# Single-pass transposes, linear attention between projections, late keys on VectorE and first loads by halves in a Perceiver block

### What does this kernel compute?

```python
# 1. cross attention; one key head and one value head serve all 16 query heads
qh = (layernorm(x) @ w_q) per head
k, v = split(ctx @ w_kv)                       # 8192 x 32 each
x = x + softmax(qh k^T / sqrt(32)) v, heads joined, @ w_concat
# 2. linear attention, q, k, v from layernorm(x) @ w_qkv + b_qkv
q, k = elu(q) + 1, elu(k) + 1
state = k^T v                                  # per head 32 x 32
x = x + (q state / (q . sum(k) + 1e-8)) @ w_proj + b_proj
# 3. experts: 8, the best 2 of each token, weighted by softmax
y_e = (silu(h @ Wu_e) * (h @ Wv_e)) @ Wo_e     # h = layernorm(x)
x = x + sum over the chosen e of w_e y_e
```

### Which lines change?

- All transposes of data read F32R words. A second set of names (`words`, `later_words`) is laid over the same memory.
- The state products use four PSUM banks, not two. Four attention tiles run ahead of the projections, and the other four between them; the splits of the expert weights on ACT and VectorE come later.
- The low parts of the second half of the second batch's keys are made in one instruction on VectorE, not in two on GpSimd.
- The first two context blocks are loaded by halves, ahead of `wkv`, and transposed half by half; the first product with `wkv` comes before the third block's transposes.

```diff
             def load_group(g):
                 load(ctx_ring[:, g % 4], ctx_dram[g], ctx_loaded[g % 4])
-            load_group(0)
+            for n in range(4):
+                g, tiles = n // 2, slice(2 * (n % 2), 2 * (n % 2) + 2)
+                load(ctx_ring[:, g, tiles], ctx_dram[g][:, tiles], s[f"first_loaded{n}"])
             load(wkv[:], w_kv.rearrange("(c p) n -> p c n", p=P), wkv_loaded)
-            for g in range(1, 4):
+            for g in range(2, 4):
                 load_group(g)
...
                 nc.gpsimd.tensor_copy(key_high[:, cols], keys).then_inc(s["late_key_hi"], 1)
                 pool.wait_ge(s["late_key_hi"], part + 1)
-                nc.gpsimd.tensor_tensor(key_low[:, cols], keys, key_high[:, cols], ALU.subtract).then_inc(s["late_key_lo"], 1)
-                pool.wait_ge(s["late_key_lo"], part + 1)
+                if part < 2:
+                    nc.gpsimd.tensor_tensor(key_low[:, cols], keys, key_high[:, cols], ALU.subtract).then_inc(s["late_key_lo"], 1)
+                    pool.wait_ge(s["late_key_lo"], part + 1)
...
-            linear_high(0)
-            linear_high(1)
-            for t in (2, 3, 4):
+            for t in range(TT - 2):
                 linear_high(t)
-                expert_high(t - 2)
-            linear_high(5)
             batch_std(2, 0)
             normalize_tile(2, 0)
             normalize_tile(2, 1)
             linear_high(6)
+            expert_high(0)
             normalize_tile(2, 2)
+            linear_high(7)
             normalize_tile(2, 3)
-            linear_high(7)
-            expert_high(3)
+            expert_high(1)
             tokens_above(2, 0)
+            expert_high(2)
             batch_std(2, 1)
...
             sigmoid(1)
+            expert_high(3)
...
             nc.vector.scalar_tensor_tensor(low, q, qpow[:, 1:2], high, ALU.mult, ALU.subtract).then_inc(s["late_q_ready"], 1)
+            dve.wait_ge(s["late_key_hi"], 4)
+            dve.wait_ge(s["last_scaled"], 1)
+            rest = slice(M // 4, M // 2)
+            nc.vector.tensor_tensor(key_low[:, rest], kv[1][:, PB // 2:].rearrange("p i n -> p (i n)"), key_high[:, rest],
+                                    ALU.subtract).then_inc(s["late_key_rest"], 1)
...
-                ps = psum[:, i % 2, :]
+                ps = psum[:, q_banks[i % 4], :]
...
-            for t in range(TT):
-                if t == TT - 1:
-                    split_linear(0)
+            def linear_heads(t):
                 dve.wait_ge(s["la_mm"], t + 1)
...
-            for t in range(TT):
-                if t:
-                    split_linear(t)
-                    add_projection(t - 1)
-                    dve.wait_ge(s["proj_added"], t)
...
-                if 2 <= t <= 3:
-                    split_expert(t - 2)
...
+            for t in range(LT):
+                linear_heads(t)
+                if t >= 2:
+                    split_linear(t - 2)
+            for t in range(TT - 1):
+                add_projection(t)
+                dve.wait_ge(s["proj_added"], t + 1)
+                if t == LT - 1:
+                    link(statistics(t))
+                    batch_statistics(2, 0)
+                else:
+                    statistics(t)
+                if t + LT < TT:
+                    linear_heads(t + LT)
+                if t + 2 < TT:
+                    split_linear(t + 2)
+                if t == LT - 1:
                     batch_middle(2, 0)
                 if t == LT + 1:
-                    split_expert(2)
+                    split_expert(0)
             tokens_below(2, 0)
...
             batch_middle(2, 1)
+            split_expert(1)
             tokens_below(2, 1)
...
-                if i % 2 == 1 and 3 <= (i + 5) // 2 < E:
-                    split_expert((i + 5) // 2)
+                if i % 2 == 1 and (i + 3) // 2 < E:
+                    split_expert((i + 3) // 2)
...
+            def turn(dst, src):
+                return nc.tensor.transpose(dst.bitcast(F32R), src, ident_r[:])
...
-                        last = nc.tensor.transpose(psum[:, tokens_banks[k, b][c], t * P:(t + 1) * P],
-                                                   normed[k, b][:, t, c * P:(c + 1) * P], ident[:])
+                        last = turn(psum[:, tokens_banks[k, b][c], t * P:(t + 1) * P],
+                                    normed_words[k, b][:, t, c * P:(c + 1) * P])
...
             for pair in range(PB - 1):
-                transpose_context(pair + 1, 0)
+                if pair:
+                    transpose_context(pair + 1, 0)
                 multiply_context(pair)
+                if pair == 0:
+                    transpose_context(pair + 1, 0)
                 transpose_context(pair + 1, 1)
...
-                if i >= 2:
-                    pe.wait_ge(s["state_done"], i - 1)
+                if i >= 4:
+                    pe.wait_ge(s["state_done"], i - 3)
...
-            pe.wait_ge(s["state_done"], 2 * DC)
...
-            for t in range(TT):
+            def attend_linear(t):
+                if t < 3:
+                    pe.wait_ge(s["state_done"], (DC, DC + 2, 2 * DC)[t])
...
-                if t >= TT - 2:
-                    turn_linear(t - (TT - 2))
+            for t in range(LT):
+                attend_linear(t)
+                if t >= 2:
+                    turn_linear(t - 2)
...
-            for t in range(2, TT):
-                project(t - 2)
-                turn_linear(t)
+            for t in range(TT - 2):
+                project(t)
+                if t + LT < TT:
+                    attend_linear(t + LT)
+                turn_linear(t + 2)
```

More of the change, by code:

```diff
@@ L123, in perceiver_block @@
         with ExitStack() as same:
-            ring_words = parts_of_arena("ring_words", {64: 32}, same)[64][:].rearrange("p (g t d) -> p g t d", g=4, t=4)
+            words = parts_of_arena("words", {0: 16, 16: 16, 40: 8, 64: 32, 144.25: 16}, same)
+        with ExitStack() as same:
+            later_words = parts_of_arena("later_words", {72: 8, 113: 8, 144: 16}, same)
         late_parts = parts_of_arena("late_parts", {0: 8, 8: 8, 16: 8, 24: 8, 32: 8, 40: 8, 48: 8, 56: 16, 72: 8, 80: 8, 88: 8,
@@ L222, in perceiver_block @@
         wo_hi = [chunks(late_parts[k], E // 2) for k in (112, 120)]
+        ring_words = words[64][:].rearrange("p (g t d) -> p g t d", g=4, t=4)
+        x_words = words[0][:].rearrange("p (t d) -> p t d", t=TT)
+        kv_words = [words[k][:].rearrange("p (i n) -> p i n", i=PB) for k in (16, 144.25)]
+        heads_words = [words[40][:].rearrange("p (t d) -> p t d", t=LT), ring_words[:, 0]]
+        la_words = later_words[144][:].rearrange("p (t d) -> p t d", t=TT)
+        normed_words = {(1, 0): later_words[113][:].rearrange("p (t d) -> p t d", t=LT),
+                        (1, 1): later_words[72][:].rearrange("p (t d) -> p t d", t=LT),
+                        (2, 0): la_words[:, 0:LT], (2, 1): la_words[:, LT:TT]}
         normed = {(1, 0): region(113, [LT, D]), (1, 1): region(72, [LT, D]),
@@ L256, in perceiver_block @@
         q_banks = (0, 1, 6, 7)
-        names = """x_loaded0 x_loaded1 wq_loaded0 wq_loaded1 wkv_loaded ctx_loaded0 ctx_loaded1 ctx_loaded2 ctx_loaded3 consts_ready
+        linear_banks = (2, 0)
+        names = """first_loaded0 first_loaded1 first_loaded2 first_loaded3 x_loaded0 x_loaded1 wq_loaded0 wq_loaded1 wkv_loaded ctx_loaded0 ctx_loaded1 ctx_loaded2 ctx_loaded3 consts_ready
             dve_link root_table_loaded exp_table_loaded bn_done std_done xn_ready middle_ready normalized
             ctx_tp turned_act turned_dve kv_mm kv_copied stat_done ext_ready kv_scaled last_scaled key_hi key_lo late_key_hi late_key_lo keys_loaded0 keys_loaded1 unit_rows units_loaded
-            x_tp x_high x_split q_mm q_copied q_pos q_neg powers_ready q_hi q_ready late_q_hi late_q_ready qparts_loaded0 qparts_loaded1 wc_loaded
+            x_tp x_high x_split q_mm q_copied q_pos q_neg powers_ready q_hi q_ready late_q_hi late_key_rest late_q_ready qparts_loaded0 qparts_loaded1 wc_loaded
             box_mm box_hi_ready box_ready box_read box_loaded0 box_loaded1 gap_ready gap_count flag_ready
@@ L319, in perceiver_block @@
             (last_split if j else last_whole)[b, h] = g
-        LATE_PARTS = 4
         X_FIRST = FIRST_KEPT * (DH + 1) // D
@@ L408, in _ @@
             sp.wait_ge(s["late_key_hi"], 4)
-            sp.wait_ge(s["late_key_lo"], 4)
+            sp.wait_ge(s["late_key_lo"], 2)
+            sp.wait_ge(s["late_key_rest"], 1)
             for blk in range(2):
@@ L703, in copy_sums @@
                 if (b, h) == (0, 0):
-                    act.wait_ge(s["late_key_lo"], LATE_PARTS)
+                    act.wait_ge(s["late_key_lo"], 2)
+                    act.wait_ge(s["late_key_rest"], 1)
                     act.wait_ge(s["keys_loaded1"], 16 * 6)
@@ L1321, in split_linear @@
                     .then_inc(s["la_split"], 1)
-            for t in range(TT):
-                if t == TT - 1:
```

(65 more changed lines are left out.)

### What did one profiled run look like?

One profiled execution on the slowest core, in us unless ns is written; L12 is line 12 of the kernel. 1 busy time (PEld: TensorE's weight loads), 2 busy tenths in 40 slices (PEclk: granted clock), 3 DMA queues, 4 the chain that ended last, 5 costly groups with the idle time before them and its releaser, 6 DMA issues.

```text
span 1491.7 us, 43052 instructions
## 1 busy us (share of the span) xinstructions
PE 1466.5 (98%) x19476; PEld 990.4 (66%) x19476; DVE 1338.5 (90%) x1068; ACT 1142.4 (77%) x1360; POOL 38.9 (3%) x50
## 2 busy tenths in 40 slices
PE   8999899999999999999999999999999999999998
PEld 5575466666666666666666666666666678877787
DVE  3867999999999999999999999999999986685666
ACT  3456799999999999999999999999999954144211
POOL 1010400000000000000000000000000000000000
PEclk8999899999999999999999999999999999999999
DMA  9848230000000000003000000000000030230001
GB/s 352 301 142 240 59 81 2 2 2 2 2 2 2 2 2 2 2 2 108 2 2 2 2 2 2 2 2 2 2 2 2 2 106 1 60 111 0 0 1 57
DMA packets 39052, 62.53 MB, mean 42 GB/s; under 512 B 3346, under 2 KB 14674, under 8 KB 38482
## 3 DMA queue, kind: packets, MB, share of 16 engines
q1 hardware_dynamic: 38868, 59.76, 12.4%
HBM read 51.27 MB, written 2.10 MB: 36 GB/s over the span
## 4 chain that ended last, share of the span: by engine, by line
PE 87%; DVE 9%; ACT 2%; issue 1%; DMA 1%; PEldq 0%; SPq 0%; DVEq 0%; PEld 0%; ACTq 0%
PE psum L1672 29%; PE psum L1721 28%; PE psum L1466 11%; PE psum L1690 7%; PE psum L1507 4%; DVE arena L1175 3%; PE psum L1495 3%; DVE late_parts L928 1%; PE psum L1887 1%; PE psum L1889 1%; PE psum L1888 1%; ACT arena L698 1%; DVE bn L894 1%; DMA arena<-in_ctx_dram 1%; ACT arena L553 0%
## 5 line engine op out<-in xcount | busy, mean ns | idle before, releaser
L1175 DVE TENSOR_TENSOR arena<-arena 128x2048 bf16<-128x2048 f32 (+1 forms) x456 | 1010.8, 2287 | 9.1 <-ACT arena L698 8.8
L698 ACT ACTIVATE arena<-psum 128x1024 f32<-128x1024 f32 x1024 | 960.8, 1033 | 58.8 <-PE psum L1672 58.6
L1721 PEld LDWEIGHTS psum<-arena 128*128 128x128 bf16 x14560 | 566.2, 98 | 217.6 <-DVE arena L1175 5.2
L1672 PE MATMUL psum<-arena 98*128 98x512 f16 x2048 | 614.2, 381 | 4.5 <-ACT arena L698 3.0
L1721 PE MATMUL psum<-arena 128*128 128x65 f16 x14560 | 593.6, 193 | 0.3 <-DVE arena L1175 0.3
L1466 PE MATMUL psum<-late_parts 128*128 128x512 f32 x864 | 204.4, 392 | 2.4 <-DVE late_parts L928 2.4
L1672 PEld LDWEIGHTS psum<-arena 98*128 98x128 f16 x2048 | 130.8, 98 | 108.0 <-ACT arena L698 101.4
L1466 PEld LDWEIGHTS psum<-late_parts 128*128 128x128 f32 x864 | 160.6, 188 | 37.3 <-DVE late_parts L928 2.1
L1690 PE MATMUL psum<-arena,resid 128*33 128x512 f32 x448 | 118.8, 609 | 0.0
L944 DVE COPY arena<-psum 128x1024 f32<-128x1024 f32 x32 | 39.1, 1222 | 49.1 <-PE psum L1495 49.0
L864 ACT ACTIVATE arena<-psum 128x512 f32<-128x512 f32 x16 | 9.6, 598 | 89.5 <-PE psum L1466 89.4
(11 more groups left out here) (190 smaller groups left out, 667.5 us busy)
## 6 DMA issues: line engine op xcount, KB each, us to landing
arena<-in_ctx_dram SPq DMA_DIRECT2D x32, 1024.0 KB, 7.9
arena<-in_L_attn_w_qkv_dram SPq DMA_DIRECT2D x3, 1024.0 KB, 9.6
resid<-in_x_dram SPq DMA_DIRECT2D x4, 512.0 KB, 8.7
arena<-arena SPq DMA_DIRECT2D x8, 256.0 KB, 3.9
arena<-in_L_ffn_Wu_dram SPq DMA_DIRECT2D x8, 256.0 KB, 5.2
arena<-in_L_ffn_Wv_dram SPq DMA_DIRECT2D x8, 256.0 KB, 5.3
arena<-in_L_ffn_Wo_dram SPq DMA_DIRECT2D x2, 1024.0 KB, 8.9
out_dram<-resid SPq DMA_DIRECT2D x8, 256.0 KB, 2.2
```

The source lines that it names most:

```text
L698: nc.scalar.activation(place_of(g), psum[:, sl:sl + 2, :].rearrange("p a n -> p (a n)"), ACT.Exp, scale=SCALE).then_inc(s["exp_done"], 1)
L1175: nc.vector.tensor_tensor(prob_lo[:, first - 1:first - 1 + size].rearrange("p a n -> p (a n)"), both, hi, ALU.subtract).then_inc(s["lo_rea ...
L1672: last = nc.tensor.matmul(psum[:, 2 * (g % 2) + a, :], kparts[0:3 * DH + 2, first:first + P], qparts[0:3 * DH + 2, b * H + h, :], start=Tr ...
L1721: mm = nc.tensor.matmul(psum[:, 4 + n % 2, t * OC:(t + 1) * OC], lhs, v, start=first and a == 0 and t == 0 and part == 0, stop=False, skip ...
```

### What were the times without the change?

| what | before |
|---|---|
| median of 3 runs | 1491.64 us (1491.29 to 1492.26) |
| the profiled execution: time, span | 1493.75 us, 1491.7 us |
| PE busy, granted clock | 1466.5 us (98%), 0.991 |
| VectorE (DVE) busy | 1338.5 us (90%) |
| ScalarE (ACT) busy | 1142.4 us (77%) |
| GpSimd (POOL) busy | 38.9 us (3%) |
| `L1175`, low parts of probabilities, 456 on DVE | 1010.8 us, 2287 ns each |
| `L698`, exponentials, 1024 on ACT | 960.8 us, 1033 ns each |
| chain that ended last | PE 87%, DVE 9%, ACT 2%, issue 1%, DMA 1% |

### Did it help?

The edit saved 0.52% of the run time.

The changed kernel takes 1484.02 us (median of 6, 1483.70 to 1485.32) beside 1491.47 us of the kernel before on the same chip: ratio 0.9948, 95% interval 0.9938 to 0.9958, so 7.5 us faster, between 6.3 and 9.2.

What follows compares the result with a forecast made beforehand. PE and VectorE run at the same pace in the unchanged main loop, so only its two ends can pay. Transposes 2.5 and 1 us, linear attention 5, start 1, late keys 0: 9.5, kept as 9, for 1483 us, between 1478 and 1488.5.

Steps and rivals of the forecast that it cites:

- Linear attention: Behind the main loop: four state banks and four attention tiles ahead of the projections end the last projection 5 us earlier.
- fall where VectorE waits: In the linear attention: the expert splits pushed later fall where VectorE waits; no separate size given.
- Transposes: 224 transposes made single-pass, 27 ns each: 2.5 us ahead of the main loop and 1 us from the rest.
- mostly on PE's path: Ahead of the main loop: the 96 changed transposes there are mostly on PE's path, worth 2.5 us.
- Behind the loop: The changed transposes other than the 96 ahead of the loop, among work that VectorE limits: 1 us.
- Start: At the kernel's start: the first key product moves up by 2 us, of which 1 us stays.
- The forecast's reason: At the start: the first key product no longer waits behind the third turned block, but that block's turn still comes.
- Late keys: Ahead of VectorE's first low part: an added 2.3 us pass, offset by a shorter 4.10 us instruction, 0 us in sum.
- The feared way to the slower side: Loop entered 2.3 us late, projections waiting about 4 us more, start limited by loads: 1493 us; slower by over 0.2%: 0.03.

### Why was the prediction right in its size and wrong in one term?

**The main cause.** The kernel is 7.5 us faster (1491.47 to 1484.02 us) mostly because in the linear attention the projections no longer stand behind all eight attention tiles. With that part of the change alone the kernel took 1485.82 us beside 1491.82 us, and the stretch from the first state product to the first expert output fell from 77.4 to 72.1 us; in the changed kernel it is 71.9 us. It has two pieces. Four PSUM banks for the states in place of two, alone, took 1.5 us off that stretch in the one trace taken (77.4 to 75.9 us). The other 3.8 us are by difference the four attention tiles moved between the projections, together with the later splits of the expert weights; no kernel held the moved tiles alone. Splitting the expert weights later, alone, gained nothing: 0.7 us was lost there, as VectorE waited 1.70 us for ScalarE's parts and PE 2.07 us for VectorE.

**Linear attention: forecast 5 us, measured 5.3 us alone.** The forecast had the first projection 13.5 us behind the first state product (13.0 measured, 20.4 before), PE setting the pace from there, and the last projection's end at 43.5 us. With the linear part alone it came at 43.3 us, in the changed kernel at 42.4 us, and before at 48.7 us; in both new kernels the first five projections follow each other every 4.0 to 4.1 us without a wait in the records. One step missed. The forecast let the later splits of the expert weights fall where VectorE waits. For the second one that is so. The first takes 1.9 us of VectorE just ahead of the tokens' low parts, and PE waits for these 0.40 us with the linear part alone and 1.02 us in the changed kernel. There 6.3 us had been gained at the end of the last projection, and 5.6 us were left at the first expert output.

**Transposes: forecast 3.5 us. This is the step that failed.** The price of 27 ns each was right for a long run of them: sixteen now last 1.48 us in the timeline, 1.91 us before. The failed step was "mostly on PE's path", with 2.5 us for the 96 transposes ahead of the main loop. With the single-pass transposes alone the kernel took 1490.64 us beside 1491.82 us, ratio 0.9991 with 1 inside its interval. Of the 96, the 32 of the tokens paid nothing: the stretch that holds them takes 46.90 us with either kind, as PE then waits 0.63 us and 0.29 us for VectorE. The 64 of the values paid 0.8 us between the first query product and the first score product. The last sixteen of them paid nothing, as they now run at half clock and take 2.33 us where they took 2.24 us.

Even the 0.8 us was gone when the loop ended, 1127.2 us behind the first query product in both kernels. What took it is not fully shown. The granted clock fell from 1.0 to 0.5 (2.4 to 1.2 GHz) near 162 us, ahead of the loop, where before it fell near 169 us, behind the first score product, and in both it was back near 179 us. At half clock the first four score products took 1.86 us, not 1.02 us. Both traces with the new transposes have the early fall, and none of the six with the old ones. But the kernel that only split the expert weights later lost as much in an unchanged loop (1032.4 us from the first score product, 1031.5 us before), with 3.4 us of half clock and a wait of PE for VectorE of 2.05 us. The Trainium skill, "TensorE: Matmul & The Clock Gate", section "What's actually happening", says that the gate follows how busy PE has been lately. The trace agrees with that only in part: PE was busy for 1.04 us of the 2 us ahead of the early fall and for 1.09 us of the 2 us ahead of the later one, but in the kernel before also for only 0.90 us between 162 and 164 us, and there the clock stayed at 1.00. So why the fall came earlier stays open.

Behind the loop, where 1 us was forecast, the transposes alone gained 0.5 us from the first state product on. Beside the reordered attention they ended the last projection 0.9 us earlier (42.4 us, not 43.3 us), and all but 0.3 us of it went into PE's longer wait for the tokens' low parts.

**Start: forecast 1 us, measured 1.1 us.** With only the new loads and order of the start, the kernel took 1490.81 us beside 1491.82 us. The second key product starts at 22.0 us in the two traces with the new start, and at 23.1 us in the mean of six with the old one, which lie between 22.45 and 23.82 us. The gain is thus 1.1 us give or take the spread of the old starts. The forecast's reason held: the first key product moves up by 3.3 us (14.48 to 11.21 us; 2 us were forecast), but the third block's transposes still follow, and the product itself is slower, 6.43 us where it took 5.74 us.

**Late keys: forecast 0 us.** With only the low parts of the second batch's late keys moved from GpSimd to VectorE, the kernel took 1490.82 us beside 1491.82 us, ratio 0.9995 (0.9986 to 1.0005), and its trace shows no gain, so a difference of 1 us between such medians shows nothing. VectorE's instruction of 4.10 us beside GpSimd shrank to 3.00 us, and the added pass took 2.28 us, so the low parts of the probabilities started 1.1 us later. The forecast left out what came next: the first two low parts had also been held up by GpSimd, for 3.12 us and 4.09 us, and now take 2.28 us each. VectorE was then ahead, and waited 1.12 us for exponentials. The Trainium skill, "SBUF — State Buffer", section "SBUF: two separate sides", says that a GpSimd instruction that reads SBUF and an instruction of VectorE with two SBUF inputs exclude each other. The trace agrees: three VectorE passes of 128x2048 beside GpSimd took 4.10, 3.12 and 4.09 us, and each ended about 2.15 us behind the end of a GpSimd instruction.

**The sum.** The parts that were shown are 5.6 us in the linear stretch, transposes included, and 1.1 us at the start: 6.7 us. The median moved 7.5 us, with an interval of 6.3 to 9.2 us. The two spans differ by 8.3 us. Most of the rest is 1.5 us between the second key product and the first query product, where the trace of before has 3.4 us of half clock (a mean of 0.83 over 10 us). Four other kernels with the same code there did not have it, and one other had. How often it strikes the timed executions of either kernel stays open, and with it 0.8 us of the median. The forecast of 9 us thus held 3.2 us that never came, for transposes that paid 0.3 us. That the result still lay 1.5 us from it is partly luck: 0.8 us of the measured difference belongs to no part of the change that the traces show.

**The feared way to the slower side** had a saturated loop entered late, projections waiting on VectorE and a start limited by loads. None of it came: the loop became 0.7 us longer, and PE waited for VectorE 0.67 us ahead of the projections and 1.02 us behind them.

### What carries over to other kernels?

When one engine must pass all tiles before the next stage starts, let half of them through, and put the rest between the next stage's products: here that was worth 3.8 us, beside 1.5 us for the removal of a PSUM wait. Price each helper that must move for it, as PE waited 1.02 us for the low parts behind a split of 1.9 us that had moved to the tail of the stage. Shorter transposes pay only where PE sets the pace: where the next product waits for another engine, they make the wait longer, as 0.40 us became 1.02 us here. Before crediting a part with 1 us, look at how far executions of the same code lie apart: 26 of the kernel before took 1490.3 to 1493.9 us.

### What did the runs show that was not expected?

- In both traces with single-pass transposes the clock fell 3.2 and 3.6 us ahead of the first score product and stayed low for 17.1 us. With the old ones it fell 1.7 to 2.8 us behind it and stayed low for 10.2 us, in five traces, and once it fell 13.3 us behind it, for 3.4 us. The 0.8 us gained ahead of the loop was gone at its end; the cause of the early fall stays open.
- One 1.1 us wait of PE near 54 us is followed in two of eight traces by 3.4 us of half clock, and sixteen matmuls that take 3.65 us take 4.83 us; in six traces it is not. That is 1.5 us between executions of the same code.
- A low part of 128x2048 takes VectorE 2.28 us, but the first two took 3.12 and 4.09 us beside GpSimd, and GpSimd's cast took 2.98 us there instead of 1.04 us. Two subtractions of GpSimd (2.12 and 4.05 us) moved into one pass of VectorE cost it 2.28 us, and three of its other passes became 3.8 us shorter together.
- The 1127.2 us from the first query product to the end of the loop came out at 1128.1 us once, with nothing changed in it: the clock stayed at 1.00 at the loop's entry, PE ran ahead, and then waited 2.05 us for VectorE.
